# Leaving the six clamped tile pairs out of the stored position term of relative attention, and adding their term by accumulating matmuls

**Trace summary.** One profiled execution on the slowest core, in us unless ns is written; L12 is line 12 of the kernel. 1 busy time (PEld: TensorE's weight loads), 2 busy tenths in 40 slices (PEclk: granted clock), 3 DMA queues, 4 the chain that ended last, 5 costly groups with the idle time before them and its releaser, 6 DMA issues. The chain is left out here.

```text
span 5387.4 us, 135398 instructions
## 1 busy us (share of the span) xinstructions
PE 4632.2 (86%) x47104; PEld 3650.2 (68%) x47104; DVE 3696.0 (69%) x6135; ACT 3176.3 (59%) x3984; POOL 363.1 (7%) x563
## 2 busy tenths in 40 slices
PE   6758888888898899899999999999999995887874
PEld 4448888888898899566666666666666663555553
DVE  4437776766676677788888888888888872444433
ACT  3446665665565666677777777777777771232221
POOL 0000000000000000000000000000000000223343
PEclk9868888888887888999999999999999997999987
DMA  8999999999999999999999999999999997234445
GB/s 198 226 254 373 360 367 362 354 375 357 356 376 359 357 368 362 254 265 271 266 267 262 261 264 261 263 267 264 268 251 267 261 236 251 98 114 160 138 161 179
DMA packets 1647273, 1475.36 MB, mean 274 GB/s; under 512 B 290640, under 2 KB 1467344, under 8 KB 1639056
## 3 DMA queue, kind: packets, MB, share of 16 engines
q1 hardware_dynamic: 1633744, 1432.32, 88.1%
q0 software_dynamic: 13440, 41.96, 2.3%
HBM read 793.44 MB, written 680.26 MB: 274 GB/s over the span
## 5 line engine op out<-in xcount | busy, mean ns | idle before, releaser
L533 DVE TENSOR_TENSOR z<-q_ps,units 128x1024 f32<-128x1024 f32 x1024 | 1246.4, 1224 | 608.1 <-PE q_ps L466 408.0
L508 ACT ACTIVATE units<-k_ps 128x1024 f32<-128x1024 f32 x1040 | 1093.7, 1059 | 764.6 <-PE k_ps L475 588.2
L787 DVE CUSTOM_DVE_ANT_0 scores<-qk_ps,a_z 128x1024 f32<-128x1024 f32 x1024 | 1251.9, 1223 | 356.8 <-DMA a_z<-z_all 241.2
L746 ACT ACTIVATE probs<-scores,minus_max 128x1024 f32<-128x1024 f32 x1024 | 1173.5, 1146 | 87.6 <-DVE minus_max L787 85.6
L686 PE MATMUL pt_ps<-a_ident,probs 128*128 128x128 f32 x8192 | 1104.2, 278 | 39.7 <-DVE probs_t L795 35.7
L475 PE MATMUL k_ps<-rising,keys 96*128 96x128 bf16 x8320 | 965.5, 272 | 145.9 <-DMA keys<-k_tiles_all 101.6
L466 PE MATMUL q_ps<-falling,queries 96*128 96x128 bf16 x8192 | 953.2, 272 | 114.9 <-DVE z L533 114.9
L686 PEld LDWEIGHTS pt_ps<-a_ident,probs 128*128 128x128 f32 x8192 | 893.9, 141 | 206.7 <-DVE probs_t L795 106.9
L475 PEld LDWEIGHTS k_ps<-rising,keys 96*128 96x128 bf16 x8320 | 877.8, 192 | 155.3 <-issue 105.7
L466 PEld LDWEIGHTS q_ps<-falling,queries 96*128 96x128 bf16 x8192 | 864.4, 193 | 125.3 <-DVE z L533 125.2
L753 ACT ACTIVATE probs_t<-pt_ps 128x512 f32<-128x512 f32 x1024 | 609.1, 595 | 339.8 <-PE pt_ps L686 339.7
(11 more groups left out here) (108 smaller groups left out, 2715.5 us busy)
## 6 DMA issues: line engine op xcount, KB each, us to landing
z_all<-z SPq DMA_DIRECT2D x1024, 512.0 KB, 9.0
a_z<-z_all SPq DMA_DIRECT2D x1024, 512.0 KB, 5.3
keys<-k_tiles_all SPq DMA_DIRECT2D x348, 256.0 KB, 8.1
queries<-q_tiles_all SPq DMA_DIRECT2D x96, 256.0 KB, 10.3
q_rows<-q_rows_all SPq DMA_DIRECT2D x768, 32.0 KB, 3.5
k_rows<-k_rows_all SPq DMA_DIRECT2D x768, 32.0 KB, 3.4
slots<-zeros SPq DMA_DIRECT2D x4, 6144.0 KB, 40.1
rows<-slots SPq DMA_DIRECT2D x48, 512.0 KB, 4.0
```

What stands on the lines that cost most here:

```text
L508: nc.scalar.activation(to, k_ps[step % 2].rearrange("p a c -> p (a c)").rearrange("p (k r q) -> p r q k", q=QS, r=STEPS), ACT.Copy).then_i ...
L533: nc.vector.tensor_tensor(z[step % SLOTS].rearrange("p q (c k) -> p q c k", k=QS), q_ps[step % 2].rearrange("p a (q c k) -> p (a q) c k", ...
L746: nc.scalar.activation(probs[t % 2][:, :], scores[t % GT][:, :], ACT.Exp, scale=-1.0, bias=minus_max[:, t % GT:t % GT + 1]).then_inc(exp_d ...
L787: nc.vector.tensor_tensor_reduce(out=scores[t % GT][:, :], in0=qk_ps[t % 2][:, :, :].rearrange("p a k -> p (a k)"), in1=z[t % ZSLOTS][:, : ...
```

**Old kernel.**

- median of 3 runs: 5390.81 us (5383.11 to 5401.09)
- the profiled execution, its own time: 5389.06 us
- span of the profile: 5387.4 us
- TensorE busy: 4632.2 us (86%)
- VectorE busy: 3696.0 us (69%)
- ScalarE busy: 3176.3 us (59%)
- mean granted TensorE clock: 0.904 of full speed
- moved by the DMA engines: 1475.36 MB, mean 274 GB/s

**Reference program.**

```python
distance = pos_q[:, None] - pos_q[None, :]          # -1023 .. 1023
pos_emb = dist_emb[MAX_POS - 1 + distance]          # MAX_POS = 512, table of 1023 rows
scores = einsum('bqhd,bkhd->bhqk', q, k) / sqrt(HEAD_DIM)
scores = scores + einsum('bqhd,qkd->bhqk', q, pos_emb)
scores = scores + einsum('bkhd,qkd->bhqk', k, pos_emb)
probs = softmax(scores, axis=-1)
ctx = einsum('bhqk,bkhd->bqhd', probs, v)
```

**Modification.** Position makes a list of the 58 blocks that are left and runs it without loops, with fixed addresses. Keys and queries are loaded from ScalarE's queue (six transfers at a time) and no longer from SyncE's. In attention, z has eight buffers, one for each query tile; its loads leave out the clamped tiles, and the columns for them stay zero, set once. For query tiles 5, 6 and 7, two more matmuls add the clamped term to the first 128, 256 or 384 columns of the scores in PSUM: the queries times the table's end, spread over the columns, and the same for the keys. VectorE spreads the table's ends once before the first addition. Elsewhere the computation is the same. The core of the diff:

```diff
+def first_tile(t):
+
+    return max(0, t - (MAX_POS + P - 1) // P)
...
-    QQ = S // (P * PER_BLOCK)
-    PAIRS = QQ * KT
+    ORDERED = []
+    for pair in range(KT // PER_BLOCK):
+        for kt in (range(KT) if pair % 2 == 0 else reversed(range(KT))):
+            ORDERED += [(pair * PER_BLOCK + h, kt) for h in range(PER_BLOCK) if kt >= first_tile(pair * PER_BLOCK + h)]
+    BLOCKS = len(ORDERED)
+    FINAL_OF_KEYS = [m for m in range(BLOCKS) if m == BLOCKS - 1 or ORDERED[m + 1][1] != ORDERED[m][1]]
+    FINAL_OF_QUERIES = {max(m for m in range(BLOCKS) if ORDERED[m][0] == t): t for t in range(KT)}
...
+        def load_queries(queue, t, half):
+            chunk = t % PER_BLOCK * 2 + half
+            for g in range(GROUPS6):
+                queue.dma_start(queries[chunk][g::GROUPS6, :, :].rearrange("d b s -> d (b s)"),
+                                scratch["q_tiles"][PART_A[g], t * 2 + half].rearrange("d h g s -> d (h g s)")
+                                ).then_inc(queries_in[chunk], 16)
+
+        def load_keys(queue, kt, half):
+            for g in range(GROUPS6):
+                queue.dma_start(keys[g::GROUPS6, half].rearrange("d b s -> d (b s)"),
+                                scratch["k_tiles"][PART_A[g], kt * 2 + half].rearrange("d h g s -> d (h g s)")
+                                ).then_inc(keys_in[half], 16)
...
-                def block_of(qq, j, kt, nxt, last=False):
-                    for h in range(PER_BLOCK):
-                        m = (j + qq * KT) * PER_BLOCK + h
-
-                        wait_apart(sp, k_terms, (m + 1) * STEPS, sp_passed)
-                        load_rising(*nxt, h)
-                        for step in range(STEPS):
-                            wait_apart(sp, q_added, START + m * STEPS + step + 1, sp_passed)
-                            first = (qq * PER_BLOCK + h) * P + step * QS
-                            sp.dma_start(scratch["z"][first // ZQ][:, bass.ds(kt, 1), first % ZQ:first % ZQ + QS, :].rearrange("b o q k -> b (o q) k"),
-                                         z[step % SLOTS][:, :, :]).then_inc(z_out[step % SLOTS], 16)
-                            if h == 0 and step == STEPS // 2 + LEAD and not last:
-
-                                wait_apart(sp, k_terms, (m + 1) * STEPS + STEPS // 2, sp_passed)
-                                load_keys(nxt[1], 0)
-                            if step == STEPS // 2 and last and qq < QQ - 1:
-
-                                wait_apart(sp, q_terms, m * STEPS + STEPS // 2, sp_passed)
-                                load_queries(qq + 1, 2 * h)
-                        if h == 0 and not last:
-
-                            wait_apart(sp, k_terms, (m + 2) * STEPS, sp_passed)
-                            load_keys(nxt[1], 1)
-
-                        wait_apart(sp, q_terms, (m + 1) * STEPS, sp_passed)
-                        load_falling(*nxt, h)
-                        if last and qq < QQ - 1:
-                            load_queries(qq + 1, 2 * h + 1)
-
+                def load_falling(m):
+                    t, kt = ORDERED[m]
+                    start = kt * P + S - P - t * P
+                    sp.dma_start(falling[m % 2][:, :], scratch["tables"][0, :, :, start:start + WIN].rearrange("d g j -> (d g) j")
+                                 ).then_inc(falling_in[m % 2], 16)
+
+                def load_rising(m):
+                    t, kt = ORDERED[m]
+                    start = S - P + t * P - kt * P
+                    sp.dma_start(rising[m % 2][:, :], scratch["tables"][1, :, :, start:start + WIN].rearrange("d g j -> (d g) j")
+                                 ).then_inc(rising_in[m % 2], 16)
+
+                for half in range(2):
+                    load_keys(sp, ORDERED[0][1], half)
+                    load_rising(half)
...
+                for m, (t, kt) in enumerate(ORDERED):
+                    if m + 2 < BLOCKS:
+
+                        sp.wait_ge(k_terms, (m + 1) * STEPS)
+                        load_rising(m + 2)
+                    for step in range(STEPS):
+                        sp.wait_ge(q_added, m * STEPS + step + 1)
+                        first = t * P + step * QS
+                        sp.dma_start(scratch["z"][first // ZQ][:, kt, first % ZQ:first % ZQ + QS, :],
+                                     z[step % SLOTS][:, :, :]).then_inc(z_out[step % SLOTS], 16)
+                    if m + 2 < BLOCKS:
+
+                        sp.wait_ge(q_terms, (m + 1) * STEPS)
+                        load_falling(m + 2)
...
+                def key_terms(m, step):
+                    half = step // (STEPS // 2)
+                    if step == 0:
+                        pe.wait_ge(rising_in[m % 2], (m // 2 + 1) * 16)
+                    if step % (STEPS // 2) == 0:
+
+                        pe.wait_ge(keys_in[half], (sum(f < m for f in FINAL_OF_KEYS) + 1) * GROUPS6 * 16)
                     wait_count(pe, k_copied, m * STEPS + step - 1)
                     for i in range(QS):
                         k = step * QS + i
-                        ins = nc.tensor.matmul(k_ps[step % 2][:, i // 4, (i % 4) * P:(i % 4 + 1) * P], keys[:, k // HK, :, k % HK],
-                                               rising[h][:, P - 1 - k:2 * P - 1 - k], start=True, stop=True)
+                        ins = nc.tensor.matmul(k_ps[step % 2][:, i // 4, (i % 4) * P:(i % 4 + 1) * P], keys[:, half, :, k % HK],
+                                               rising[m % 2][:, P - 1 - k:2 * P - 1 - k], start=True, stop=True)
                     ins.then_inc(k_terms, 1)
...
-                with pe.Fori(0, PAIRS) as n:
-                    for h in range(PER_BLOCK):
-                        m = n * PER_BLOCK + h
-                        nxt = 1 - h
-                        pe.wait_ge(falling_in[h], (n + 1) * 16)
-                        for kind, step in ORDER:
-                            if kind == "query":
-                                if step % (STEPS // 2) == 0:
-                                    pe.wait_ge(queries_in[2 * h + step // (STEPS // 2)], (n // KT + 1) * GROUPS6 * 16)
-                                query_terms(m, h, step)
-                            else:
-                                if step == 0:
-
-                                    pe.wait_ge(rising_in[nxt], (n + 1 + h) * 16)
-                                if nxt == 0 and step % (STEPS // 2) == 0:
-
-                                    pe.wait_ge(keys_in[step // (STEPS // 2)], ((n + 1) // KT * (KT - 1) + (n + 1) % KT + 1) * GROUPS6 * 16)
-                                key_terms(m + 1, nxt, step)
+                    key_terms(0, step)
+                for m in range(BLOCKS):
+                    for kind, step in ORDER:
+                        if kind == "query":
+                            query_terms(m, step)
+                        elif m + 1 < BLOCKS:
+                            key_terms(m + 1, step)
...
-                with act.Fori(0, PAIRS) as n:
-                    for h in range(PER_BLOCK):
-                        m = n * PER_BLOCK + h
-                        for step in range(STEPS):
-
-                            act.wait_ge(q_added, START + m * STEPS + step + 1)
-                            copy(m + 1, 1 - h, step)
+                    copy(0, step)
+                for m in range(BLOCKS):
+                    for step in range(STEPS):
+
+                        act.wait_ge(q_added, m * STEPS + step + 1)
+                        if m + 1 < BLOCKS:
+                            copy(m + 1, step)
+                        if step % (STEPS // 2) == STEPS // 2 - 1:
+                            half = step // (STEPS // 2)
+
+                            if m + 1 in FINAL_OF_KEYS and m + 2 < BLOCKS:
+                                load_keys(act, ORDERED[m + 2][1], half)
+                            t = FINAL_OF_QUERIES.get(m, KT)
+                            if t + PER_BLOCK < KT:
+                                load_queries(act, t + PER_BLOCK, half)
...
-    ZSLOTS = 4
+    FAR = [first_tile(t) * P for t in range(KT)]
+    FIRST_FAR = min(t for t in range(KT) if FAR[t])
...
-        z = [sb(f"a_z{i}", [P, S]) for i in range(ZSLOTS)]
+        z = [sb(f"a_z{t}", [P, S]) for t in range(KT)]
+        far_falling = sb("far_falling", [ROWS, max(FAR)], BF16)
+        far_rising = sb("far_rising", [ROWS, P], BF16)
+        far_ends = sb("far_ends", [ROWS, 2], BF16)
...
                 def load_z(h, t):
-                    sp.dma_start(z[t % ZSLOTS].rearrange("p (c k) -> p c k", k=P),
-                                 scratch["z"][t * P // ZQ][bass.ds(h % HG * (BH // HG) + h // HG, 1), :, t * P % ZQ:t * P % ZQ + P, :].rearrange("o c q k -> (o q) c k")).then_inc(z_in[t % ZSLOTS], 16)
+                    sp.dma_start(z[t][:, FAR[t]:S].rearrange("p (c k) -> p c k", k=P),
```

(137 more changed lines are left out.)

3 lines of the change are left out of this document (removed).

**After the run.** The kernel now needs 4.4% less time.

The changed kernel takes 5152.42 us (median of 4 runs, 5150.46 to 5156.62) against 5386.96 us for the kernel before in the same comparison. The ratio is 0.9561, with a 95% interval of 0.9541 to 0.9581: 234.5 us faster. Repeated on another chip the ratio was 0.9509 (0.9490 to 0.9527).

A forecast was written before the change was run, and what follows sets the result against it. The prediction took transfers to bound position, and transfers, VectorE's wait for z and TensorE nearly equally to bound attention. Position's 140 us gain less attention's 25 us loss made 115 us faster: 5275 us, range 5200 to 5350 us.

The forecast's parts named there:

- TensorE's price of a head of attention: Attention: with the added matmuls, TensorE needs 17.6 to 17.9 us a head, 0 to 30 us more over 128 heads.
- The main cause of the gain: Position: six of 64 blocks are left out, worth 168 us by time or 156 us by bytes.
- The allowance for ScalarE's bursts: Position: key and query loads issued six at a time hold ScalarE's copies back, so 140 us is taken off.
- Position is held by transfers: Position, 600 to 1200 us: transfer engines are busy throughout at 362 GB/s, although TensorE is busy 88%.
- floor of 1.42 us a step: Position: an undisturbed step takes about 1.42 us, against 1.75 us for each VectorE addition.
- the slack in which the bursts were to be absorbed: Position: the room between 1.42 and 1.75 us a step should absorb most of the delay to ScalarE's copies.
- The added products: Attention: six matmuls a head over 1536 columns cost 0.95 us in proportion, about 1.25 us with weight loads.
- TensorE's work before: Attention before the change: TensorE is busy 944 of 1000 us, read as 16.7 us a head.
- The start of attention: Attention's start: about 12 us more, as VectorE waits for table ends queued behind eight z loads.
- The strongest way to be slower: Position stalls 1 us in each of 116 half blocks, attention 0.7 us a head: about 5440 us; slower given 0.07.

**Why the prediction was wrong.**

**The step that failed most was TensorE's price of a head of attention.** The forecast gave it 17.6 to 17.9 us with the added products, so attention was to become 25 us slower, its start included. It measured 17.12 us a head, and attention with its start became 51.5 us faster. A second step failed in position, where an allowance for the issuing of loads on ScalarE was made and the runs showed no such cost.

**The main cause of the gain was named rightly.** It is the six blocks that position no longer makes. With those blocks put back and everything else of the change kept, the kernel took 5305.26 us instead of 5148.15 us on the same chip: 157 us of the 265 us that the change brings there (234.5 us on the chip of the first comparison). The forecast priced them at 156 us by bytes and 168 us by time.

**The allowance for ScalarE's bursts was the step that failed in position.** For the six transfers in a row that ScalarE now issues, the forecast went from 168 us by time (156 by bytes) down to 140. The bursts are real: TensorE waits 107 us of 1200 for ScalarE's copies. But the placing that they replace had a price as well, and the forecast counted the new wait without crediting the old ones. These are two waits of the kernel before, in the same stretch:

```profile
DVE z L533 <- DMA z_all<-z: 102.5, 30, 6.1
...
PE k_ps L475 <- DMA keys<-k_tiles_all: 67.3, 26, 6.6
```

With the loads of keys and queries put back on SyncE, position took 1626.4 us, against 1613.5 us in the changed kernel and 1614.7 us for the same position code on the same chip. So moving the loads cost nothing, where up to 28 us had been set down; it may have brought some 12 us, within the 15 us by which equal code differed between two chips.

The rest of position's miss of 46 us is not settled to the microsecond. The stage became 186.3 us shorter and the six blocks are 144 to 158 us of that, so some 28 to 43 us came with the new code, where the forecast had a loss. That code is the move of the loads and the code without loops, and how the gain splits between them is open: code without loops alone was not measured. Its size is uncertain too. With no tile left out, the new code and the eight buffers together gained 33.8 us on one chip (5362.08 to 5328.28), of which the buffers' 30.6 us would leave position only some 5 (attention's start took 1.7 us longer). On another chip the kernel before was 108.0 us slower than the changed kernel with all blocks in position, of which attention's 50 us leave 58. These two are estimates, as both take attention of the kernel before from the one profile of it.

The Trainium skill, "Trainium Kernel Development and Optimization", section Key Constraints, says that transfers issued from different engines all run on the same 16 DMA engines and that spreading them only saves issue time. That agrees with the small effect of the move here, 12.9 us of 1613.

**"Position is held by transfers" was half right.** The DMA share of 1.00 was read as the one limit. With only the first keys and queries loaded, a step fell from 1.74 to 1.53 us and no further, though the DMA share had dropped to 0.88; TensorE was then busy 98%. The forecast's floor of 1.42 us a step was taken from two undisturbed additions, in a stretch where the granted clock was 1.00. It does not hold at the lower clock. These are TensorE's weight loads in the changed kernel, eight to a row and two rows to a step, first at a granted clock of 0.50 (1.2 GHz) and then at 1.00 (2.4 GHz):

```profile
1034.18 0.92 PEld L451 LDWEIGHTS q_ps<-falling,queries 96*128 96x128 bf16 x8
1035.03 0.92 PEld L465 LDWEIGHTS k_ps<-rising,keys 96*128 96x128 bf16 x8
1035.89 0.92 PEld L451 LDWEIGHTS q_ps<-falling,queries 96*128 96x128 bf16 x8
...
1039.92 0.83 PEld L465 LDWEIGHTS k_ps<-rising,keys 96*128 96x128 bf16 x8
...
1040.64 0.82 PEld L451 LDWEIGHTS q_ps<-falling,queries 96*128 96x128 bf16 x8
...
1041.35 0.84 PEld L465 LDWEIGHTS k_ps<-rising,keys 96*128 96x128 bf16 x8
```

The clock of the two stretches is the third number from the end:

```profile
1034.00:1037.00 3.00, 3.00 (x31) 3.00 (x30) 2.19 (x2) 1.76 (x2) 0.00 (x0) 0.50 0.95 382
...
1040.00:1042.00 2.00, 2.00 (x25) 2.00 (x25) 1.60 (x3) 1.62 (x2) 0.00 (x0) 1.00 0.81 317
```

From the first to the third row of each kind a step takes 1.71 us at the lower level and 1.43 us at the higher. Mixed by the mean clock of the stretch, that gives an estimate of 1.53 us for the changed kernel (0.82) and 1.49 us without the reloads (0.89). So the measured steps, 1.74 and 1.53 us, are 0.21 and 0.04 us above the chain: the stalls nearly went, and the higher clock gave the other 0.04 us. It also means that the slack in which the bursts were to be absorbed was about 0.2 us a step (1.75 less 1.53 at the clock of 0.83 before) and not 0.33. For the change itself this did not matter, since a left-out block takes its stores, matmuls, copies and additions with it, and is worth its full share under either limit.

**Attention was forecast the wrong way round, 25 us slower where it was 51.5 us faster, both with its start.** This is the larger miss, 76 of 123 us. The mechanism was right: a wait for transfers was exchanged for TensorE. In the changed kernel TensorE is busy 1000 of 1000 us there, and VectorE waits for it and no longer for z. Two sizes were wrong, both in the same direction:

- *The added products.* The forecast took 0.63 us for a pair of 512 columns with its weights, scaled that by columns and added weight loads: 0.95 to 1.25 us a head. Without the products attention took 2111.5 us and with them 2191.1: 0.62 us a head. Here is one head of the changed kernel, with TensorE's weight loads for tiles without and with the products; of the last tile the added products are shown too. Start and duration in us come first; the score step reaches from the load of `qk_ps` to the load of `pv_ps`:

```profile
2999.95 0.21 PEld L658 LDWEIGHTS qk_ps<-k_rows,q_rows 96*128 96x128 bf16 x2
...
3000.59 0.38 PEld L695 LDWEIGHTS pv_ps<-probs_t,v_head 128*32 128x32 f32 x16 [0.42 <-issue]
...
3002.09 0.10 PEld L658 LDWEIGHTS qk_ps<-k_rows,q_rows 96*128 96x128 bf16 x1
...
3002.84 0.38 PEld L695 LDWEIGHTS pv_ps<-probs_t,v_head 128*32 128x32 f32 x16 [0.26 <-issue]
...
3004.24 0.10 PEld L658 LDWEIGHTS qk_ps<-k_rows,q_rows 96*128 96x128 bf16 x1
...
3005.09 0.38 PEld L695 LDWEIGHTS pv_ps<-probs_t,v_head 128*32 128x32 f32 x16 [0.32 <-issue]
...
3006.49 0.10 PEld L658 LDWEIGHTS qk_ps<-k_rows,q_rows 96*128 96x128 bf16 x1
...
3006.60 0.10 PEld L663 LDWEIGHTS qk_ps<-far_falling,q_rows 96*128 96x128 bf16 x1
3006.82 0.32 PE L663 MATMUL qk_ps<-far_falling,q_rows 96*128 96x384 bf16 x1
3006.82 0.10 PEld L665 LDWEIGHTS qk_ps<-k_rows,far_rising 96*128 96x128 bf16 x1
...
3007.45 0.38 PEld L695 LDWEIGHTS pv_ps<-probs_t,v_head 128*32 128x32 f32 x16 [0.37 <-issue]
```

  The step takes 0.64 us without products, and 0.75, 0.85 and 0.96 us with two of 128, 256 and 384 columns. So they add 0.11, 0.21 and 0.32 us: the columns at 2.4 GHz (2 x 128 / 2.4 = 107 ns, 2 x 384 / 2.4 = 320 ns) and nothing visible for the weights. The 0.63 us of the plain pair holds 0.2 us that belong to the step and not to its columns (2 x 512 / 2.4 = 427 ns), and scaling by columns had carried that into the new work. The Trainium skill, "TensorE: Matmul & The Clock Gate", section Step-by-step: what each phase is for, says that a weight load can be pulled ahead of matmuls in flight; these rows agree, as the second product's load starts at 3006.82, with the first product's matmul, and the step grows by the columns alone.

- *TensorE's work before.* The forecast read 16.7 us a head from TensorE's busy share (944 of 1000 us). With the products taken out of the changed kernel, TensorE is busy all the time at 16.50 us a head. In the kernel before it had gaps, and its busy time was 0.2 us too long as a measure of the work. Over 128 heads that is 26 us.

Together: 16.50 + 0.62 = 17.12 us a head, as measured, where the forecast had 17.6 to 17.9. The kernel before took 17.59 us.

**Why attention gained at all.** It had been held by transfers, and three changes act one after the other, in us a head: 17.59 before; 17.35 with eight buffers of z and whole tiles; 16.50 with the loads cut as well; 17.12 with the added products. So the shorter loads brought 109.9 us, measured on one chip, and the products took 79.6 us back. The buffers brought 30.6 us, for which the forecast had no term; that figure compares profiles of two chips, and the 33.8 us by which that whole kernel gained on its own chip leave room for it only if the new code of position gave next to nothing there. Without the products, the kernel took 5079.14 us on the chip where the kernel before took 5362.08.

**The start of attention was about right.** From the last store to the first addition it took 9.4 us longer, against 12 forecast. VectorE's last wait there is for the table ends, which are issued after the eight loads of z:

```profile
1999.70 0.36 DVE L829 COPY far_falling<-far_ends 96x384 bf16<-96x384 bf16 x1 [21.47 <-DMA far_ends<-tables]
```

With eight loads of whole tiles and no table ends, the same gap was 20.6 us, 1.7 more than the 18.9 before. So most of the 9.4 us are the table ends.

**The strongest way to be slower did not come about.** This rival of 5440 us charged each half block 1 us for the bursts and for fetching the code without loops, and each head of attention 0.7 us. Position's step became 0.02 us shorter and a head 0.48 us. The instruction queue's traffic rose from 0.69 to 2.52 MB, but its packets took 0.2% of the engines' time.

**What to carry to other kernels.**

Where an extra matmul goes between long ones, as here, price it by its columns at the granted clock, and not by scaling the whole step: the step's fixed part (0.2 of 0.63 us here) does not grow with it. Where a wait ends in one place because another one begins, credit the wait that goes before charging the one that comes. And when three limits lie within 7% of each other, as they did here at 16.5 to 17.6 us a head, a few tenths of a microsecond in any of them decide the sign, so take TensorE's floor from stretches without gaps and not from its busy share. Where the granted clock of a stretch is below 1, a floor read from a few steps at the higher level is too low. And a difference between profiles of two chips needs the reference's own time on both beside it.

**What the runs showed of the hardware.**

- At a granted clock of 1.00, matmuls put between two of 512 columns cost their columns alone at 2.4 GHz: 0.11, 0.21 and 0.32 us for two of 128, 256 and 384, each with a weight load of its own. In position, by contrast, groups of eight matmuls of 128 columns, each with a weight load, start 0.72 and 0.71 us apart at that clock (1039.92, 1040.64 and 1041.35 us), 1.7 times their columns (8 x 128 / 2.4 = 427 ns).
- At a granted clock of 0.50 the same groups start 0.85 and 0.86 us apart (1034.18, 1035.03 and 1035.89 us), which is their columns at 1.2 GHz (8 x 128 / 1.2 = 853 ns). So half the clock made this step 1.2 times as long and not twice.
- Attention's loads of z, in runs of 512 bytes of HBM, filled the DMA share at 263 to 267 GB/s. Position, whose stores of z are in runs of 4 KB, filled it at 362 to 371 GB/s. A share of 1.00 at one rate says nothing of the other stage's rate. Attention mostly reads HBM and position mostly writes it, so these stages do not show whether the run's length or the direction makes the difference.
